# An attention-like interaction network on one core: W moved from GpSimd to VectorE, four rounds of exponentials added in two pairs, two issues reordered

### What does this kernel compute?

```python
for wq, wk, wv, cw in params:                 # two layers: g = 40, then 200
    x0_wk, x0_wv, xi_wq = inputs * wk, inputs * wv, res * wq
    phi = jnp.einsum('bfk,bgk->bkfg', x0_wk, xi_wq)
    alpha = jax.nn.softmax(phi, axis=2)       # over f, the 40 fields
    x = alpha * jnp.transpose(x0_wv, (0, 2, 1))[:, :, :, None]
    out = jnp.einsum('bkc,cj->bjk', x.reshape(Bb, Kk, -1), cw[0])
    res = out
```

### What was edited?

GpSimd's two operations for W (subtract the maximum, multiply by the mask) become two operations of VectorE, placed between the first and the second two `norm`s; the mask moves to PSUM. `a_s` gets two buffers. GpSimd adds rounds 0 and 1, and now also rounds 2 and 3, into the one buffer `pair`; the second addition is the last work of its turn. TensorE sums three groups (pair, pair, round 4) where it summed four. On ScalarE the first layer's exponential goes behind the one of round 0; the second copy of the reciprocals goes behind round 3. The load of `er` is issued before that of `ea`.

```diff
 # SyncE
-                if live(t + 5):
-                    load_er(t + 5)          # was behind store_c(t + 2)
+                if live(t + 5):
+                    load_er(t + 5)          # now behind load_rec(t - 1)
                 if live(t + 3):
                     load_ea(t + 3)
 # GpSimd
-            def add_pair(t, u):
-                pool.wait_ge(s["exp_made"], t * 5 + 2)
-                pool.tensor_tensor(pair[:], ex[:, u, :, 0, :], ex[:, u, :, 1, :], ALU.add)
+            def add_pair(t, u, r):
+                pool.wait_ge(s["exp_made"], t * 5 + r + 2)
+                if counts(2 * t + r // 2):
+                    pool.wait_ge(s["pair_summed"], 2 * t + r // 2)
+                pool.tensor_tensor(pair[:], ex[:, u, :, r, :], ex[:, u, :, r + 1, :], ALU.add
...
-                if live(t + 1):
-                    make_w(t + 1, 1 - u)
                 if live(t + 2):
-                    make_as(t + 2)
+                    make_as(t + 2, u)
                 if live(t):
                     make_vsel(t, u)
-                    add_pair(t, u)
+                    add_pair(t, u, 0)
                 if fetched is not None:
                     fetch_some(t, u, *fetched)
                 if live(t + 3):
                     scale_x0(t + 3, 1 - u)
+                if live(t):
+                    add_pair(t, u, 2)
 # VectorE
+            def make_w(t, u):
+                dve.wait_ge(s["amax_made"], t + 1)
+                if counts(5 * (t - 1)):
+                    dve.wait_ge(s["phi_made"], t * 5 - 5)
+                for h in range(KH):
+                    n = F * KL
+                    dve.scalar_tensor_tensor(
+                        out=wphi[:, u, h * n:(h + 1) * n].rearrange("p (f k) -> p f k", k=KL),
+                        in0=a_s[:, u, h * F:(h + 1) * F].unsqueeze(2).to_broadcast([P, F, KL]),
+                        scalar=a_max[:, h:h + 1], in1=mask.unsqueeze(1).to_broadcast([P, F, KL]),
+                        op0=ALU.subtract, op1=ALU.mult).then_inc(s["w_made"], 1)
...
-                if live(t + 2):
-                    max_a(t + 2)
+                if live(t + 1):
+                    max_a(t + 1, 1 - u)
+                    make_w(t + 1, 1 - u)
 # ScalarE
-                if live(t + 3):
-                    exp_0(t + 3, 1 - u)
                 for r in range(Q):
                     if live(t):
                         exp_1(t, u, r)
-                    if r == 2 and live(t - 1) and not last_quad(t - 1):
-                        copy_rec(t - 1, 0)
-                        copy_rec(t - 1, 1)
+                    if r == 0 and live(t + 3):
+                        exp_0(t + 3, 1 - u)
+                    if r in (2, 3) and live(t - 1) and not last_quad(t - 1):
+                        copy_rec(t - 1, r - 2)
 # TensorE, turn t
                 if live(t - 1):
+                    sums_of(t - 1, 1 - u, 2)
                     sums_of(t - 1, 1 - u, Q - 1)
                 if live(t):
                     phi_of(t, u, 0, step)
...
                 if live(t):
                     phi_of(t, u, 3)
-                    sums_of(t, u, 2)
+                    sums_of(t, u, 0)
...
                     phi_of(t, u, 4)
-                    sums_of(t, u, 3)
-                    sums_of(t, u, 1)
```

More of the change, by code:

```diff
@@ L103, in cin_tower @@
         quad = cst[:, P + K:P + K + NB]
-        mask = sb("mask", [P, KL])
         mask8 = sb("mask8", [P, F8])
@@ L122, in cin_tower @@
         abc = sb("abc", [P, 2, 3, F])
-        a_s = sb("a_s", [P, KH * F])
+        a_s = sb("a_s", [P, 2, KH * F])
         a_max = sb("a_max", [P, KH])
-        a_m = sb("a_m", [P, KH * F])
         ends = sb("ends", [P, 2])
@@ L173, in cin_tower @@
         low0 = pR[:, 0, 2 * G + F:2 * G + 2 * F]
+        mask = pR[:, 1, 2 * G:2 * G + KL]
         names = """loaded_idx cw0_turned cw1_turned loaded loaded_top fetched zeroed const_step
-            ekf_kept e2_kept rows_stored e_turned e_kept er_loaded ea_loaded abc_made as_made amax_made am_made w_made
+            ekf_kept e2_kept rows_stored e_turned e_kept er_loaded ea_loaded abc_made as_made amax_made w_made
             vsel_made phi0_made guard_step phi0_shifted exp0_made sum0_made rec0_made x0_scaled x0_made
             x0_turned x0T_kept out0_made out0_kept z0_made z0_kept c_made c_stored u_loaded xphi_made
-            phi_made exp_made pair_made sums_made rec_made rec_spread rec_stored rec_copied mult_made x_summed xsum_kept spilled
+            phi_made exp_made pair_made pair_summed sums_made rec_made rec_spread rec_stored rec_copied mult_made x_summed xsum_kept spilled
             step_loaded step_turned step_kept step_made z1_added
@@ L396, in make_abc, with make_as @@
                                    w_row[:, 2:4, :], ALU.mult).then_inc(s["abc_made"], 1)
[L398 to L412, removed]
+            def make_as(t, u):
                 pool.wait_ge(s["ea_loaded"], t * 16 + 16)
-                if counts(t):
-                    pool.wait_ge(s["am_made"], t)
-                pool.tensor_tensor(a_s[:], ea[:], ws[:].rearrange("p h f -> p (h f)"), ALU.mult).then_inc(s["as_made"], 1)
+                if counts(t - 1):
+                    pool.wait_ge(s["w_made"], t * KH - KH)
+                pool.tensor_tensor(a_s[:, u, :], ea[:], ws[:].rearrange("p h f -> p (h f)"), ALU.mult).then_inc(s["as_made"], 1)
             def make_vsel(t, u):
@@ L425, in make_vsel @@
                                    wm[:].unsqueeze(1).to_broadcast([P, NB, n, F8]), ALU.mult).then_inc(s["vsel_made"], 1)
-            def add_pair(t, u):
-                pool.wait_ge(s["exp_made"], t * 5 + 2)
-                if counts(t):
-                    pool.wait_ge(s["sums_made"], t)
-                pool.tensor_tensor(pair[:], ex[:, u, :, 0, :], ex[:, u, :, 1, :], ALU.add).then_inc(s["pair_made"], 1)
+            def add_pair(t, u, r):
[3 more added lines that the diff above has]
+                pool.tensor_tensor(pair[:], ex[:, u, :, r, :], ex[:, u, :, r + 1, :], ALU.add
+                                   ).then_inc(s["pair_made"], 1)
             def scale_x0(t, u):
@@ L489, in _ @@
             dve.memset(sel[:], 0.0).then_inc(k, 1)
-            dve.tensor_tensor(mask[:], delta[:, 0:KL], delta[:, KL:K], ALU.add).then_inc(k, 1)
+            dve.tensor_tensor(mask, delta[:, 0:KL], delta[:, KL:K], ALU.add).then_inc(k, 1)
             dve.tensor_reduce(mask8[:], ident.rearrange("p (f k) -> p f k", k=KL), AX_X, ALU.add).then_inc(k, 1)
@@ L497, in _ @@
             for h in range(KH):
-                dve.tensor_copy(sel[:, h, h:K:KH], mask[:]).then_inc(k, 1)
+                dve.tensor_copy(sel[:, h, h:K:KH], mask).then_inc(k, 1)
             dve.tensor_scalar(sgn[:], sgn[:], 2.0, -1.0, ALU.mult, ALU.add).then_inc(k, 1)
@@ L550, in make_c, with max_a @@
                 dve.tensor_tensor(c1[:], pO[:, 0:G], wq1_row[:], ALU.mult).then_inc(s["c_made"], 1)
-            def max_a(t):
+            def max_a(t, u):
                 dve.wait_ge(s["as_made"], t + 1)
                 if counts(t):
-                    dve.wait_ge(s["am_made"], t)
-                dve.tensor_reduce(a_max[:], a_s[:].rearrange("p (h f) -> p h f", h=KH), AX_X, ALU.max
+                    dve.wait_ge(s["w_made"], t * KH)
+                dve.tensor_reduce(a_max[:], a_s[:, u, :].rearrange("p (h f) -> p h f", h=KH), AX_X, ALU.max
                                   ).then_inc(s["amax_made"], 1)
+            def make_w(t, u):
[9 more added lines that the diff above has]
+                        op0=ALU.subtract, op1=ALU.mult).then_inc(s["w_made"], 1)
             def ends0(t, u):
@@ L674, in copy_rec @@
                 act.wait_ge(s["mult_made"], t * 4 + j + 1)
+                if j == 1:
+                    act.wait_ge(s["w_made"], KH * min(t + 3, QUADS) if isinstance(t, int) else t * KH + 3 * KH)
                 act.wait_ge(rec_loaded[j], t * 16 + 16)
@@ L806, in sums_of @@
             def sums_of(t, u, r):
-                if r == 1:
-                    pe.wait_ge(s["pair_made"], t + 1)
-                else:
-                    pe.wait_ge(s["exp_made"], t * 5 + r + 1)
+                if r == Q - 1:
+                    pe.wait_ge(s["exp_made"], t * 5 + Q)
+                else:
+                    pe.wait_ge(s["pair_made"], 2 * t + r // 2 + 1)
+                if r == 0 and counts(t):
+                    pe.wait_ge(s["rec_made"], t)
                 if r == 2 and counts(t):
-                    pe.wait_ge(s["rec_made"], t)
-                if r == Q - 1 and counts(t):
                     pe.wait_ge(s["xsum_kept"], t)
@@ L817, in sums_of @@
                     for b in range(NB):
-                        src = pair[:, b, h * G:(h + 1) * G] if r == 1 else ex[:, u, b, r, h * G:(h + 1) * G]
+                        src = ex[:, u, b, r, h * G:(h + 1) * G] if r == Q - 1 else pair[:, b, h * G:(h + 1) * G]
                         ins = pe.matmul(pS[K * b:K * b + K, :], sel[:, h, :], src,
```

(19 more changed lines are left out.)

### What does the profiler show before the change?

How to read it: one execution, slowest core, us unless ns; L and a number is a source line. 1 busy time by engine, 2 the same in 40 slices (tenths; PEclk the granted TensorE clock), 3 DMA queues, 4 the chain that set the end, 5 groups by cost and what they waited for, 6 DMA issues and landing times.

```text
span 2909.4 us, 103325 instructions
## 1 busy us (share of the span) xinstructions
PE 2620.9 (90%) x42256; PEld 2067.8 (71%) x42256; DVE 1973.9 (68%) x1919; ACT 1700.7 (58%) x2243; POOL 2349.9 (81%) x1444
## 2 busy tenths in 40 slices
PE   0668989889999999999999999999999999999977
PEld 0546767667777777777777777777777777777745
DVE  1356767667777777767777677677778777777630
ACT  1346666656666666666666666665666666666521
POOL 6859999978888899988888899887888888888600
PEclk9989999999999999999999999999999999999979
DMA  3321111121222222222222222222222222222222
GB/s 89 88 61 53 51 54 52 53 64 52 56 63 69 62 75 61 71 78 68 71 71 66 68 68 64 65 67 78 75 65 70 76 63 71 71 65 73 70 81 91
DMA packets 207020, 197.02 MB, mean 68 GB/s; under 512 B 52281, under 2 KB 205497, under 8 KB 206938
## 3 DMA queue, kind: packets, MB, share of 16 engines
q1 hardware_dynamic: 201818, 193.26, 23.8%
q0 software_dynamic: 5120, 2.63, 0.6%
HBM read 141.48 MB, written 62.03 MB: 70 GB/s over the span
## 4 chain that ended last, share of the span: by engine, by line
PE 43%; POOL 19%; issue 11%; DVE 9%; DMA 8%; ACT 6%; SPq 4%; ACTq 0%; DVEq 0%; POOLq 0%
PE pO L863 10%; PE pF L838 9%; PE pSX L886 6%; PE pSX L819 6%; DVE ex L542 5%; PE pF L790 5%; POOL x L439 4%; POOL pair L431 4%; DMA er<-e_rows 3%; POOL x L436 3%; POOL x L446 3%; ACT ex L664 2%; POOL stage L380 2%; DVE sum L513 2%; PE pR L874 2%
## 5 line engine op out<-in xcount | busy, mean ns | idle before, releaser
L664 ACT ACTIVATE ex<-pF 128x1600 f32<-128x1600 f32 x640 | 967.3, 1511 | 659.0 <-PE pF L838 658.4
L542 DVE TENSOR_TENSOR ex<-ex,pR 128x2000 f32<-128x2000 f32 x512 | 1121.5, 2232 | 131.5 <-PE pR L874 86.5
L838 PE MATMUL pF<-xphi,wphi 32*128 32x200 f32 x10240 | 619.4, 356 | 78.2 <-ACT ex L664 56.0
L863 PE MATMUL pO<-cw_sb,x0T 124*128 124x200 f32 (+1 forms) x3328 | 634.9, 342 | 1.5 <-ACT x0T L651 1.5
L863 PEld LDWEIGHTS pO<-cw_sb,x0T 124*128 124x128 f32 (+1 forms) x3328 | 556.6, 191 | 62.5 <-issue 60.3
L838 PEld LDWEIGHTS pF<-xphi,wphi 32*128 32x128 f32 x10240 | 422.8, 185 | 236.2 <-ACT ex L664 104.1
L527 DVE RECIPROCAL rec<-pSX 128x200 f32<-128x200 f32 x128 | 180.2, 1408 | 564.6 <-PE pSX L819 564.6
L431 POOL TENSOR_TENSOR pair<-ex 128x1600 f32<-128x1600 f32 x128 | 460.4, 3597 | 23.7 <-ACT ex L664 23.7
L439 POOL TENSOR_TENSOR x<-x,abc 128x1600 f32<-128x1600 f32 x128 | 462.6, 3614 | 10.0
L886 PE MATMUL pSX<-ex,vsel 128*32 128x200 f32 x8192 | 443.6, 335 | 0.6 <-DVE ex L542 0.6
L446 POOL TENSOR_TENSOR x<-abc 128x1600 f32<-128x1600 f32 x128 | 368.4, 2878 | 51.4 <-PE pF L790 45.2
(11 more groups left out here) (87 smaller groups left out, 2532.7 us busy)
## 6 DMA issues: line engine op xcount, KB each, us to landing
rec_bc<-r_rows SPq DMA_DIRECT2D x254, 200.0 KB
c_rows<-c SPq DMA_DIRECT2D x256, 100.0 KB
u<-c_rows SPq DMA_DIRECT2D x128, 200.0 KB, 2.4
cwq<-cw_b SPq DMA_DIRECT2D x96, 195.3 KB
x_scratch<-xsum SPq DMA_DIRECT2D x128, 125.0 KB, 2.7
xq<-x_scratch SPq DMA_DIRECT2D x96, 125.0 KB
r_rows<-rec SPq DMA_DIRECT2D x127, 50.0 KB, 1.9
ex<-cw_b SPq DMA_DIRECT2D x32, 195.3 KB
```

Of the source, the lines that this page charges most:

```text
L542: dve.tensor_tensor(ex[:, u, b, :, :], ex[:, u, b, :, :], pR[:, b % 2, 0:KH * G].unsqueeze(1).to_broadcast([P, Q, KH * G]), ALU.mult).then ...
L664: nc.scalar.activation(ex[:, u, :, r, :], pF[:, :, 0:KH * G], ACT.Exp).then_inc(s["exp_made"], 1)
L838: ins = pe.matmul(pF[:, b, h * G:(h + 1) * G], wphi[K * b:K * b + K, u, n:n + P], xphi[K * b:K * b + K, u, h * G:(h + 1) * G], start=True, ...
L863: ins = pe.matmul(pO[:, 0:G], x0T[0:n, ch, :], cw0_sb[0:n, ch, :], start=(ch == 0), stop=(ch == NCH - 1))
```

### How long did it take before?

| what | before |
|---|---|
| time, median of 3 | 2912.59 us (2911.3 to 2914.14) |
| profiled execution, its own time | 2911.25 us |
| its span in the trace | 2909.4 us |
| PE, POOL, DVE, ACT busy, share of the span | 90%, 81%, 68%, 58% |
| a turn with lookups, from one reciprocal of `sums_of` to the next (1671.28, 1692.42, 1713.40 us) | 21.1 us |
| a turn without lookups (2019.32, 2039.41, 2059.32 us) | 20.0 us |
| GpSimd's idle time before the first `abc` of a turn, waiting for the load of `er` | 259.0 us in 128 turns |
| PE's idle time before the turning of `x0`, waiting for GpSimd's last scaling (L439) | 88.8 us |
| granted TensorE clock, mean | 0.981 of full speed (2.4 GHz) |

### What was expected?

A closed loop through GpSimd's second pair, TensorE's scores and ScalarE's exponentials was to bound the turns: 68 x 1.2 us + 60 x 2.3 us = 220 us more, 3132 us, put at 3128 us for irregular turns, range 3050 to 3175 us.

### What happened to the run time?

The edit cost 6.0% of the run time.

| what | before | after |
|---|---|---|
| time, median | 2913.36 us (2911.3 to 2919.16) | 3090.2 us (3085.27 to 3091.89) |
| ratio to before, 95% interval | | 1.0601 [1.0581, 1.062] |
| span of the profiled execution | 2909.4 us | 3087.6 us |
| a turn with lookups, reciprocal to reciprocal, mean of two neighbours | 21.05 us | 23.10 us |
| a turn without lookups | 20.00 us | 21.07 us |

The kernel became 177 us slower; 3128 us (3050 to 3175) had been predicted. Both kinds of turn grew: about 60 x 2.05 = 123 us and 64 x 1.07 = 68 us, together 191 us. The first and last turns gave 8 us back, and the few irregular turns around the ends of the loops some 6 us more.

What follows compares the result with a forecast made beforehand.

Steps and rivals of the forecast that it cites:

- a closed round: Second pair on GpSimd, TensorE's sums and next scores, ScalarE's exponentials, GpSimd's first pair, scalings, second pair: 20.9 us a turn.
- work taken from GpSimd ahead of its first addition: On GpSimd ahead of the first pair: work that left there saves nothing, since GpSimd waits there.
- turns without lookups at 21.2 us: Length of the closed loop with hand-overs, against 20.0 us before; 68 turns x 1.2 us more.
- VectorE's round: VectorE's own round, with 1.5 us more for W, comes to about 20.2 us and stays below the loop.
- turns with lookups at 23.4 us: Lookups stand inside the loop on GpSimd and add 2.2 us, against 21.1 us before; 60 turns x 2.3 us more.
- the 0.3 us added for hand-overs: Hand-overs between engines in the loop, taking its sum from 20.9 us to about 21.2 us.
- the first, last and irregular turns: Some irregular turns may absorb a little of the loss: 3128 us forecast instead of the summed 3132 us.
- The other side: TensorE and GpSimd far enough apart that only work counts: turns 19.3 and 20.9 us, about 2857 us; chance of faster 0.07.

### Why was the prediction right, and where its sizes were off?

Main cause: TensorE needs GpSimd's second addition, the last work of GpSimd's turn, ahead of the next quad's scores; those scores lead over ScalarE's exponentials back to GpSimd's first addition. With the addition made and TensorE not waiting for it, the kernel took 2903.9 us; with TensorE waiting, 3090.2 us. The wait costs 186 us, more than the whole loss of 177; the addition itself costs 6 us (2897.5 us without it).

- The prediction said that a closed round, and not any engine's work, sets the turn: right. In the changed kernel GpSimd is 80% busy and idles 373 us ahead of its additions, and TensorE idles 104 us ahead of the sums of a pair. TensorE's busy time fell by 25 us and bought nothing.
- It said that work taken from GpSimd ahead of its first addition saves nothing there: right for turns without lookups. With W (2.7 us a turn) back on GpSimd, 345 us more work, they took the same 21.07 us. Turns with lookups took about 0.8 us more, and the kernel 34 us; TensorE's granted clock in a stretch of such turns was then 0.91 instead of 0.98, and how much of the 34 us is the clock's was not separated.
- It put turns without lookups at 21.2 us, as the length of that round: measured 21.07. It also said that VectorE's round, put at 20.2 us, stays below. This step missed: there is a mixed round, from the reciprocal of the sums over two norms and the first layer's small reciprocal to GpSimd's scalings and the second addition, which ends 0.2 us behind the other and holds these turns. The round that the prediction added up is 20.84 us long there, so that 21.2 came so near is in part luck. With the first layer's exponential put ahead again, which shortens only the predicted round, they didn't move (21.07 us), while turns with lookups fell by 0.22.
- It put turns with lookups at 23.4 us, 2.3 us more a turn: measured 23.10 and 2.05 more. The sum of the parts without hand-overs, 20.9 and 2.2 us, was right; the 0.3 us added for hand-overs were not there. In the trace neighbouring operations start before the shown end of the last one (additions of 3.59 us start 3.55 us after the operation before, exponentials of 1.50 us start 1.40 us apart), which takes back about as much as the waits cost.
- The forecast was 38 us too high. Turns with lookups account for 15 us of it (60 x 0.25). Turns without lookups account for about 14 (68 x 1.2 forecast; 64 x 1.07 measured), and the first, last and irregular turns, for which the forecast took off 4 us and which gave back about 14, for the other 10.
- The other side, 2857 us if only the engines' work counted (from its own turns of 19.3 and 20.9 us it comes to about 2853): too low even without the new wait. With the second addition made but unused by TensorE the kernel took 2903.9 us. Without the second addition a turn with lookups took 20.97 us, held by a shorter round through the turning of x0; the second addition lengthened that round by 2.1 us.
- W on VectorE, the earlier load of er and the reordering together, without the second addition: 2897.5 us, 0.65% faster than before. GpSimd's wait for the load of er fell from 259 to 35 us in that kernel, but its wait for TensorE's turning of x0, ahead of the next x0, rose from 45 to 249 us: most of the time that was freed went to another wait.

What stays open: how the 0.65% divide between W, er and the exponential was not tried. In the changed kernel, the place of the first layer's exponential behind round 0 costs 15 us (3075.1 us with it ahead).

One more run shows other rounds close behind this one. With TensorE's scores of round 0 put ahead of the last sums, it no longer waited for the addition (0.2 us instead of 104), and yet the kernel took 3188.8 us: the sums and the reciprocal then stood ahead of the scores of round 1, and turns with lookups took 22.88 us, turns without 22.24.

### What carries over to other kernels?

Before work is moved, follow what the moved operation needs and who waits for it once around all the queues, in their program order: if the path comes back to the operation one turn later, its length is a floor for the turn, however idle the engines are. Here an addition of 3.6 us, placed last in one engine's turn and needed first in another's, made the turn 2.1 us longer, though the engine that makes it had the time for it. Work placed just ahead of a wait inside the same round cost nothing in turns where it only filled the gap. Before the order in one queue is changed to cut a round, the rounds that lie close behind have to be added up with the new order too: here the wait went, and another round had grown in its place.

### What did the runs show of the hardware?

- VectorE's subtract-and-multiply over 128x640 took 0.88 us, both halves 1.67 us, where GpSimd took 2.7 us for the same W (0.32 and 2.37).
- Where TensorE had waited 3.25 us for an exponential, in an irregular turn of the changed kernel, the next matmuls ran at half the granted clock, 1.2 instead of 2.4 GHz: sixteen of them took 1.71 us and not 0.96. Timeline, and busy times and clock by stretch (the figure before the last two), of the kernel after:

```profile
2130.03 1.71 PE L839 MATMUL pF<-xphi,wphi 32*128 32x200 f32 x16 [3.25 <-ACT ex L665]
```

```profile
2130.00:2134.00 4.00, 3.97 (x56) 2.70 (x60) 3.82 (x6) 2.09 (x3) 3.92 (x4) 0.50 0.00 0
...
2350.00:2371.00 21.00, 19.29 (x317) 15.31 (x313) 17.08 (x17) 13.05 (x17) 18.04 (x10) 1.00 0.25 68
```

The mean granted clock fell from 0.981 to 0.966. It isn't the cause of the longer turns: between 2200 and 2500 us turns without lookups hold 1.00 and are 1.07 us longer, and turns with lookups at 1.00 throughout (1669.89 to 1692.96, and on to 1716.12 us) took 23.07 and 23.16 us, as long as the next one at 0.93 (23.05 us).
